# An fp32 attention and FFN layer: projection input laid out by channel on the host, values stored with 16 columns a head

## What was changed

A second copy of x, transposed on the host to channel by token, is a further input, and `project` loads its blocks straight into `x_t`. The PE transposes, their copies on ACT and the one-column edge are gone. The convolution takes its left tap for the first output column in a small instruction of its own, from the block before. The PSUM banks that are free now make a second set for q, k and v. In DRAM the values have 16 columns a head; the ones are written into `v_s` once by DVE, and the loads of values fill only the first 16 of each 32 columns: eight transfers a group, one for each key tile, with 16 values (64 bytes) in a run. `finish` still reads x by token.

```diff
-def build_layer(nc, x, wq_t, wk_t, wv_t, wo_t, w1_q, w2_q, cols, rows, out):
+def build_layer(nc, x, x_c, wq_t, wk_t, wv_t, wo_t, w1_q, w2_q, cols, rows, out):
     x_blk = x.rearrange("(n t p) c -> n p t c", t=TT, p=P)
     out_blk = out.rearrange("(n t p) c -> n p t c", t=TT, p=P)
     scratch = lambda name, shape: nc.dram_tensor(name, shape, F32, kind="Internal").ap()
     q_hi_d, q_lo_d = scratch("q_hi_d", [NB, C, QB]), scratch("q_lo_d", [NB, C, QB])
     k_hi_d, k_lo_d = scratch("k_hi_d", [B, C, NK]), scratch("k_lo_d", [B, C, NK])
-    v_d = scratch("v_d", [B, NK, H * VC])
+    v_d = scratch("v_d", [B, NK, C])
+    x_cols = x_c.rearrange("b (c p) n -> b p c n", p=P)
...
-    vs = e["v_d"][b].rearrange("(t p) c -> p t c", p=P)[:, :, g * HG * VC:(g + 1) * HG * VC]
-    sp.dma_start(e["v_s"][g][:, :, :, :].rearrange("p t h c -> p t (h c)"), vs).then_inc(e["kv_loaded"][g], 16)
+    vs = e["v_d"][b].rearrange("(t p) (h d) -> p t h d", p=P, d=D)
+    for t in range(KT):
+        sp.dma_start(e["v_s"][g][:, t, :, 0:D], vs[:, t, g * HG:(g + 1) * HG, :]).then_inc(e["kv_loaded"][g], 16)
...
-        x_in = [sb(f"x_in{j}", [P, TT, C]) for j in range(BPB)]
-        x_t = [sb(f"x_t{i}", [P, CC, QB + 1]) for i in two]
+        x_t = [sb(f"x_t{j}", [P, CC, QB]) for j in range(BPB)]
...
-        v_f = [sb(f"v_f{i}", [P, KB // P, H, VC]) for i in two]
-        xt_ps = [ps(f"xt_ps{c}", [P, QB]) for c in range(CC)]
-        q_ps = [ps(f"q_ps{c}", [P, QB]) for c in range(CC)]
-        k_ps, v_ps = ps("k_ps", [P, CC, KB]), ps("v_ps", [P, KB // P, C])
+        v_f = [sb(f"v_f{i}", [P, KB // P, C]) for i in two]
+        q_ps = [[ps(f"q_ps{i}_{c}", [P, QB]) for c in range(CC)] for i in two]
+        k_ps = [ps(f"k_ps{i}", [P, CC, KB]) for i in two]
+        v_ps = [ps(f"v_ps{i}", [P, KB // P, C]) for i in two]
...
-                sp.dma_start(x_in[j][:, :, :], x_blk[BPB * b + j]).then_inc(x_loaded[j], 16)
+                sp.dma_start(x_t[j][:, :, :], x_cols[b][:, :, j * QB:(j + 1) * QB]).then_inc(x_loaded[j], 16)
...
-                done = 2 * m + 5
+                done = 2 * m + 7
...
-                sp.dma_start(by_row(v_d[b][keys, :]), v_f[i][:, :, :, :].rearrange("p t h c -> p t (h c)"))\
-                    .then_inc(stored[i], 16)
+                sp.dma_start(v_d[b][keys, :].rearrange("(t p) n -> p t n", p=P), v_f[i][:, :, :]).then_inc(stored[i], 16)
...
-                    sp.wait_ge(turned, CC * (BPB * b + j + 1))
+                    m = BPB * b + j
+
+                    sp.wait_ge(q_mm, 1 + CC * m + 2 * CC)
+                    sp.wait_ge(begun, 1)
+                    sp.wait_ge(conv_up, 1 + CU * m + (2 * CU if j + 1 < BPB else CU))
                     sp.wait_ge(begun, 1)
                     load(b + 1, j)
...
+            sp.wait_ge(ones_up, G)
             load_kv(sp, e, 0, 0)
...
-            def turn(b, j):
-
-                m, i = BPB * b + j, j % 2
-                pe.wait_ge(x_loaded[j % BPB], 16 * (b + j // BPB + 1))
-                for c in range(CC):
-                    pe.wait_ge(xt_up, CC * m + c + 1)
-                    for t in range(TT):
-                        last = pe.transpose(xt_ps[c][:, t * P:(t + 1) * P], x_in[j % BPB][:, t, c * P:(c + 1) * P],
-                                            ident[:, :])
-                    last.then_inc(turned, 1)
-
             def products(b, j):
                 m, i = BPB * b + j, j % 2
 
-                pe.wait_ge(xt_up, CC * m + 2 * CC)
+                pe.wait_ge(x_loaded[j], 16 * (b + 1))
...
+                        last = pe.matmul(q_ps[i][h][:, :], wq[:, c, h * P:(h + 1) * P], x_t[j][:, c, :],
...
-                nc.scalar.activation(v_f[i][:, :, :, 0:D], v_ps[:, :, :].rearrange("p t (h d) -> p t h d", h=H),
-                                     ACT.Copy).then_inc(v_up, 2)
-
-            act.sem_inc(xt_up, CC)
-            act.sem_inc(q_up, CC)
-            act.wait_ge(ones_up, 2)
-            turned_out(0, 0)
-            each_block(act, turned_out, products_out)
+                nc.scalar.activation(v_f[i][:, :, :], v_ps[i][:, :, :], ACT.Copy).then_inc(v_up, 2)
+
+            act.sem_inc(q_up, 2 * CC)
+            each_block(act, products_out)
...
-                    dve.scalar_tensor_tensor(out=conv[i][:, c, :], in0=x_t[i][:, c, 2:QB + 1:2], scalar=w(c, 2),
-                                             in1=acc[1][:, c, :], op0=ALU.mult, op1=ALU.add).then_inc(conv_up, 1)
+                    dve.scalar_tensor_tensor(out=conv[i][:, c, 1:KB], in0=x_t[j][:, c, 1:QB - 1:2], scalar=w(c, 0),
+                                             in1=acc[1][:, c, 1:KB], op0=ALU.mult, op1=ALU.add).then_inc(conv_up, 1)
+
+                    if j == 0:
+                        dve.tensor_copy(conv[i][:, c, 0:1], acc[1][:, c, 0:1]).then_inc(conv_up, 1)
+                    else:
+                        dve.scalar_tensor_tensor(out=conv[i][:, c, 0:1], in0=x_t[j - 1][:, c, QB - 1:QB],
+                                                 scalar=w(c, 0), in1=acc[1][:, c, 0:1], op0=ALU.mult, op1=ALU.add)\
+                            .then_inc(conv_up, 1)
...
+            for g in range(G):
+                dve.memset(v_s[g][:, :, :, :], 1.0).then_inc(ones_up, 1)
...
-        QL, KVL, ML, OS = 6 * 16, 7 * 16, 2 * 16, 16
+        QL, KVL, ML, OS = 6 * 16, (6 + KT) * 16, 2 * 16, 16
...
+        "x_c": np.asarray(L0_attn_x).transpose(0, 2, 1),
```

More of the change, by code:

```diff
@@ L254, in project @@
 def project(nc, e):
-    x_blk, col, ident, wq, wk, wv, qb_scaled = (
-        e[k] for k in ("x_blk", "col", "ident", "wq", "wk", "wv", "qb_scaled"))
+    x_cols, col, wq, wk, wv, qb_scaled, v_s = (e[k] for k in ("x_cols", "col", "wq", "wk", "wv", "qb_scaled", "v_s"))
     q_hi_d, q_lo_d, k_hi_d, k_lo_d, v_d = (e[k] for k in ("q_hi_d", "q_lo_d", "k_hi_d", "k_lo_d", "v_d"))
@@ L270, in project @@
         k_lo = [sb(f"k_lo{i}", [P, CC, KB], F32R) for i in two]
-        v_f = [sb(f"v_f{i}", [P, KB // P, H, VC]) for i in two]
-        xt_ps = [ps(f"xt_ps{c}", [P, QB]) for c in range(CC)]
-        q_ps = [ps(f"q_ps{c}", [P, QB]) for c in range(CC)]
-        k_ps, v_ps = ps("k_ps", [P, CC, KB]), ps("v_ps", [P, KB // P, C])
+        v_f = [sb(f"v_f{i}", [P, KB // P, C]) for i in two]
+        q_ps = [[ps(f"q_ps{i}_{c}", [P, QB]) for c in range(CC)] for i in two]
+        k_ps = [ps(f"k_ps{i}", [P, CC, KB]) for i in two]
+        v_ps = [ps(f"v_ps{i}", [P, KB // P, C]) for i in two]
         x_loaded = [sem(f"x_loaded{j}") for j in range(BPB)]
         stored = [sem(f"stored{i}") for i in two]
-        turned, xt_up, edge_up, acc_up, conv_up = (sem(n) for n in ("turned", "xt_up", "edge_up", "acc_up", "conv_up"))
+        acc_up, conv_up = sem("acc_up"), sem("conv_up")
         q_mm, k_mm, v_mm = sem("q_mm"), sem("k_mm"), sem("v_mm")
@@ L282, in project, with each_block @@
         ST = 5 * 16
+        CU = 2 * CC
         block = ctx.enter_context(nc.Block())
-        def each_block(eng, start, end):
+        def each_block(eng, body):
             with eng.Fori(0, B - 1) as b:
                 for j in range(BPB):
-                    start(b, j + 1)
-                    end(b, j)
+                    body(b, j)
             for j in range(BPB):
-                if j + 1 < BPB:
-                    start(B - 1, j + 1)
-                end(B - 1, j)
+                body(B - 1, j)
         @block.sync
@@ L312, in store @@
                 sp.dma_start(by_row(k_lo_d[b])[:, :, keys], k_lo[i][:, :, :].bitcast(F32)).then_inc(stored[i], 16)
-                sp.dma_start(by_row(v_d[b][keys, :]), v_f[i][:, :, :, :].rearrange("p t h c -> p t (h c)"))\
-                    .then_inc(stored[i], 16)
+                sp.dma_start(v_d[b][keys, :].rearrange("(t p) n -> p t n", p=P), v_f[i][:, :, :]).then_inc(stored[i], 16)
             sp.sem_inc(begun, 1)
-            for given in (edge_up, conv_up, k_up, *stored):
+            for given in (conv_up, *stored):
                 sp.sem_inc(given, 1)
+            sp.sem_inc(k_up, 1 + CC)
             sp.sem_inc(v_mm, 2)
             sp.sem_inc(q_mm, 1 + CC)
-            sp.sem_inc(lo_up, 3)
-            sp.sem_inc(v_up, 3)
+            sp.sem_inc(lo_up, 5)
+            sp.sem_inc(v_up, 5)
             for j in range(BPB):
@@ L360, in products @@
                     for c in range(CC):
-                        last = pe.matmul(q_ps[h][:, :], wq[:, c, h * P:(h + 1) * P], x_t[i][:, c, 1:QB + 1],
+                        last = pe.matmul(q_ps[i][h][:, :], wq[:, c, h * P:(h + 1) * P], x_t[j][:, c, :],
                                          start=c == 0, stop=c == CC - 1)
                     last.then_inc(q_mm, 1)
-                pe.wait_ge(conv_up, 1 + CC * m + CC)
+                pe.wait_ge(conv_up, 1 + CU * m + CU)
                 pe.wait_ge(k_up, 1 + CC * m)
@@ L368, in products @@
                     for c in range(CC):
-                        last = pe.matmul(k_ps[:, h, :], wk[:, c, h * P:(h + 1) * P], conv[i][:, c, :],
```

(36 more changed lines are left out.)

## What the kernel has to compute

```python
q = x @ q_w.T + q_b
xd = conv_general_dilated(x by channel, conv_w, window_strides=(2,), padding=[(1, 1)],
                          feature_group_count=C) + conv_b      # 3 taps for each channel
k = xd @ k_w.T + k_b
v = xd @ v_w.T + v_b
att = softmax((q @ k.T) / sqrt(16))                            # for each head
a = (att @ v) @ out_w.T + out_b
x = layernorm(x + a)
# FFN: weights dequantised from integers, 256 -> 1024 -> 256
h = layernorm(x) * ln_gamma + ln_beta
z = silu(h @ w1 + fc1_bias) @ w2 + fc2_bias
out = layernorm(x + (x + 0.5 * z))
```

## Where the time went without the edit

| | us |
|---|---|
| median of 3 runs | 4224.58 (4217.02 to 4227.49) |
| profiled execution | 4227.69 |
| its span | 4225.9 |
| PE busy | 3946.8 (93%) |
| DVE busy | 3649.6 (86%) |
| ACT busy | 2659.5 (63%) |
| POOL busy | 846.1 (20%) |
| mean granted PE clock | 0.959 of full |

### One profiled run, no edit

The page is one execution under the profiler, slowest core; times in us unless marked ns, Lnnn a source line. Parts: engine busy times, 40 slices in busy tenths (PEclk is TensorE's granted clock), DMA queues, the critical chain, the costliest instruction groups (busy, mean ns, idle before and its releaser), DMA issues. The chain is left out here.

```text
span 4225.9 us, 77942 instructions
## 1 busy us (share of the span) xinstructions
PE 3946.8 (93%) x22952; PEld 2074.1 (49%) x22952; DVE 3649.6 (86%) x4565; ACT 2659.5 (63%) x5027; POOL 846.1 (20%) x535
## 2 busy tenths in 40 slices
PE   7989999999999999999999999999858888888888
PEld 5653333333333333333333333333247777777777
DVE  6658999999999999999999999999569889988897
ACT  3436888888888888888888888888623333333332
POOL 5430000000000000000000000000046666666664
PEclk9988999999999999999999999999878998999899
DMA  7992113104113113112211311411021111111110
GB/s 254 338 295 46 32 40 73 32 28 85 31 31 81 31 31 66 46 32 55 58 31 43 70 31 31 82 31 31 33 78 53 60 59 66 60 59 59 64 60 25
DMA packets 217884, 286.38 MB, mean 68 GB/s; under 512 B 25521, under 2 KB 127921, under 8 KB 217778
## 3 DMA queue, kind: packets, MB, share of 16 engines
q1 hardware_dynamic: 217778, 285.33, 24.1%
HBM read 165.69 MB, written 118.49 MB: 67 GB/s over the span
## 5 line engine op out<-in xcount | busy, mean ns | idle before, releaser
L685 DVE TENSOR_REDUCE half_max<-first_ps 128x2 f32<-128x1024 f32 x2048 | 2412.8, 1221 | 264.2 <-PE first_ps L579 260.4
L660 ACT ACTIVATE probs<-score_ps 128x512 f32<-128x512 f32 x4096 | 2114.9, 603 | 569.3 <-PE score_ps L604 569.3
L604 PE MATMUL score_ps<-q_s,k_s 49*128 49x512 f32 x4096 | 1439.8, 476 | 21.4 <-DMA q_s<-max_row 6.4
L604 PEld LDWEIGHTS score_ps<-q_s,k_s 49*128 49x128 f32 x4096 | 571.6, 185 | 1284.2 <-ACT probs L660 1173.7
L614 PE MATMUL pv_ps<-probs,v_s 128*32 128x512 f32 x8192 | 1099.4, 609 | 0.0
L579 PE MATMUL first_ps<-k_s,q_s 48*128 48x512 f32 x4096 | 905.7, 421 | 20.2 <-PEq L639 12.2
L903 ACT ACTIVATE tanh<-fc_ps,b_half 128x512 f32<-128x512 f32 x256 | 176.2, 688 | 742.3 <-PE fc_ps L855 546.2
L1031 POOL TENSOR_TENSOR num<-num,rden 128x1024 f32<-128x1024 f32 x32 | 78.0, 2439 | 2784.0 <-DMA rden<-rden_d 2784.0
L579 PEld LDWEIGHTS first_ps<-k_s,q_s 48*128 48x128 f32 x4096 | 403.8, 187 | 72.7 <-DVE half_max L685 18.7
L1012 POOL TENSOR_TENSOR a_lo<-act_f,a_hi 128x512 fp32r<-128x512 f32 x256 | 360.3, 1408 | 297.5 <-DVE a_hi L962 297.5
L855 PE MATMUL fc_ps<-h_hi,w_hi 128*128 128x512 f32 x512 | 221.7, 433 | 144.6 <-DVE h_lo L950 141.6
(11 more groups left out here) (84 smaller groups left out, 2984.8 us busy)
## 6 DMA issues: line engine op xcount, KB each, us to landing
q_s<-q_hi_d SPq DMA_DIRECT2D x512, 64.0 KB, 2.1
o_d<-o_sb SPq DMA_DIRECT2D x128, 256.0 KB, 2.0
x_in<-x_in SPq DMA_DIRECT2D x32, 512.0 KB, 5.0
q_hi_d<-q_hi SPq DMA_DIRECT2D x32, 512.0 KB, 3.1
q_lo_d<-q_lo SPq DMA_DIRECT2D x32, 512.0 KB, 4.0
v_d<-v_f SPq DMA_DIRECT2D x32, 512.0 KB, 4.4
k_s<-k_hi_d SPq DMA_DIRECT2D x128, 128.0 KB, 4.3
v_s<-v_d SPq DMA_DIRECT2D x32, 512.0 KB, 6.4
```

Source lines behind the costliest of these rows:

```text
L604: pe.matmul(bank(s, u)[:, :], k_s[g][at, a, t * P:(t + 1) * P], q_s[g][at, a, :], start=True, stop=True).then_inc(scored, 1)
L660: nc.scalar.activation(probs[s % 2][:, u, :], bank(s, u)[:, :], ACT.Exp).then_inc(exped, 1)
L685: dve.reduce_max(half_max[g % 2][:, :, a * TT + t, keys], first_ps[keys][:, :, :], AX.X)\
```

## Timing with the edit

About level: a run takes 0.28% less time than it did.

| | before | after |
|---|---|---|
| median, us (19 runs each) | 4223.33 (4207.07 to 4227.49) | 4211.56 (4202.34 to 4215.72) |
| ratio, 95% interval | 1 | 0.9972 (0.9965 to 0.998) |
| span of the profiled execution | 4225.9 | 4211.2 |
| PE busy | 3946.8 | 3915.0 |
| packets under 512 B | 25521 | 160177 |

The changed kernel is 12 us faster, 0.28%; the profiled executions differ by 14.7 us. The prediction was 41 us slower.

What follows compares the result with a forecast made beforehand. The prediction took PE and DMA together to hold the projection, with DMA setting the gain. Its terms summed as 4225 - 26 + 17 + 53 = 4269 us; it forecast 4265 us, range 4200 to 4350 us.

Steps and rivals of the forecast that it cites:

- DMA sets the gain: 26 us in the projection: Projection: transfers at 339 GB/s limit each block, so fewer bytes save about 0.8 us in each of 32 blocks, 26 us.
- A run of 64 bytes costs 25 ns, a group's load 4.2 us more: Loads of values: 4096 runs of 64 bytes at an estimated 25 ns make a group's load 6.4 us, not 2.2.
- The start of attention and the first load lose 17 us: Start of attention: the first maxima queue behind the loads of values while PE idles; four groups cost 17 us.
- PE loses 1.9 us at each of 28 groups, 53 us: Last block of a sequence: maxima queue behind longer loads on SP, costing PE 1.9 us a group, 28 times, 53 us.
- the slack of 2.3 us: Ends of sequences: maxima could come about 2.3 us later before PE's first score needing them had to wait.
- The strongest way to the other side: Whole kernel: runs at 15 ns or less, last blocks hidden by slack, start losing 6 us, about 4205 us; faster 0.29.

## Looking back

### Why the prediction was wrong

The prediction said 41 us slower; measured are 12 us faster. The main cause of the gain is that PE no longer makes the transposes, and PE set the projection's period: it fell from 7.77 to 6.89 us, and the stage's end from 298.6 to 276.4 us. The main cause of the miss is the price of a run (one contiguous piece of a transfer) of 64 bytes, taken as 25 ns on one of the 16 transfer engines and measured as 11.

- **"DMA sets the gain: 26 us in the projection."** The size was near, 23.8 us in 27 of the 32 blocks and 22.1 us for the stage; the reason was wrong. It was luck: PE without its transposes needs 6.89 us a block, and the bytes at 339 GB/s gave 7.0. With the transposes kept and only the values narrowed, the bytes fell by a tenth and the period stayed at 7.77 us, with the DMA share at 0.91. With the transposes gone and the values kept wide, the period was 7.17 us at 367 GB/s. A DMA share of 1.00 at 339 GB/s had been read as the limit; no engine waited for a transfer there, and 8% more was reached later, though with x in runs of 2 KB in place of 1 KB. Narrow values are worth 0.28 us a block, and that only because the transposes went first.

- **"A run of 64 bytes costs 25 ns, a group's load 4.2 us more."** This step failed, and the sign of the result hung on it. It was an estimate between 15 and 34 ns, and the price lay below both. In the changed kernel 1688 runs took 18.6 us of transfer engines' time, 11 ns each; with all loads made twice it was 10.6 ns. By 11 ns a group's 4096 runs take 2.8 us on 16 engines, against 2.2 us for its 1024 long ones: 0.6 us more in place of 4.2. The Trainium skill, "DMA: Bandwidth & Descriptors", section "Specifications", puts the least transfer for line rate at 512 bytes. The traces agree that runs below 512 bytes are slower: 64-byte runs moved 54 to 59 GB/s at a share near 0.6, 93 to 97 for a share of 1, and 512-byte runs 291 GB/s at 1.20, some 240 for a share of 1. Its section "Why small descriptors are slow (HBM only)" has a fixed overhead for each packet. The trace agrees in kind: the bytes fell eightfold and the time of a run from 34 to 11 ns.

- **"The start of attention and the first load lose 17 us."** Against the kernel before they lost 7.1: 4.3 us at the start (from attention's first matmul to the first score that needs maxima) and 2.8 us in the last four blocks of the projection. The first maxima were late as foretold, but the transfers were not what held them: they landed 2.7 us after their issue, against 9.7 before. SP was late: a group's eight loads hold its issues for 5.5 to 6.1 us there, and the maxima were issued 34.7 us into the start, against 23.3. With eight transfers of 512-byte runs a load holds SP for 3.7 to 4.2 us, and the start took 31.6 us against 37.4.

- **"PE loses 1.9 us at each of 28 groups, 53 us."** This term failed with the price of a run: 0.6 us more for a load is below the slack of 2.3 us that the prediction had counted, so nearly nothing is left of it. The changed kernel lost 2.3 us in the whole of attention, with six waits of less than 1.3 us, one at the end of each of six sequences. From issuing a group's next keys to issuing its next queries SP took 9.89 us at the first group, against 9.92 before: the shorter landing pays for the longer issues. The mechanism, SP's one line of loads and maxima with some slack, was right in kind; the size of the slack was not measured by itself. With all loads of values made twice, attention lost 129.5 us, 4.6 us a group, and the kernel took 4355.7 us.

- **The strongest way to the other side** was 15 ns a run or less, 6 us lost at the start and the slack hiding the rest, 4205 us. It was the way it went, and 4211.6 lies near its time. The predicted sum with measured terms (27 periods, last four blocks, start, attention) is 4225 - 24 + 3 + 4 + 2 = 4210.

- The second set of PSUM banks had no term in the sum and needs none: with one set the kernel took 4213.3 us.

### What to carry to other kernels

When one stretch shows a full engine and a DMA share of 1.00, take each away in thought and look for the row that tells them apart. Even periods, and no wait for a transfer, speak for the engine: the periods of the kernel before lie within 0.15 us of one another, and where ACT and DVE waited for stores they scattered from 6.5 to 8.1 us. Scatter alone does not speak against it: with one set of PSUM banks the periods lay between 6.6 and 7.6 us, at the same mean of 6.89. Price short runs before they decide a sign, and look at the issuing queue as well as at the bytes. With the transposes gone and the values kept wide this kernel took 4202.0 us, below the 4211.6 of the whole change: the two halves of a change are best timed apart.

### What the runs showed of the hardware that was not expected

- The busy share of the DMA engines does not stop at 1. It was 1.00 at 339 to 346 GB/s with no engine waiting for a transfer, 1.03 at 367 GB/s with ACT waiting for a store in each block (65.9 us in 20 blocks), and 1.20 at 291 GB/s in the tail of a load in the kernel before.
- Waits of PE cost more than their length. With all loads of values made twice, PE waited 84.9 us at the ends of sequences and attention grew by 129.5; PE's busy time for the same matmuls grew from 2705.2 to 2757.0 us. In the 5 us around the end of one wait of 3.4 us the granted clock was 0.71 on average, between the levels of 0.5 (1.2 GHz) and 1.0 (2.4 GHz).
- DVE's first step of the convolution, the same 128x256 operation, took 465 ns on average in the kernel before, 866 in the changed one and 1900 with wide values and no transposes. Here are the groups of instructions of the last two, 100 to 240 us, first the changed kernel's:

```profile
L405 DVE TENSOR_SCALAR acc<-x_t,col 128x256 f32<-128x256 f32 x41 | 33.9, 866 | 0.0
L429 DVE CAST k_hi<-k_f 128x512 fp32r<-128x512 f32 x21 | 32.3, 1540 | 24.7 <-ACT k_f L385 24.7
```

```profile
L406 DVE TENSOR_SCALAR acc<-x_t,col 128x256 f32<-128x256 f32 x40 | 74.4, 1900 | 0.0
...
L430 DVE CAST k_hi<-k_f 128x512 fp32r<-128x512 f32 x20 | 8.4, 420 | 0.0
```

  The cast of `k_hi` went the other way, 1540 against 420 ns. The long instructions are those that run beside POOL's subtractions. With wide values two of the first steps ran from 150.67 to 154.40 us and POOL's two subtractions from 150.50 to 154.25. In the changed kernel two of them ended at 151.81 and POOL's `k_lo` ran from 150.30 to 151.67. That suggests that DVE is held while POOL works; no run here took POOL's work away to show it.
